# Attention with unnormalised exponentials: the values' result scaled by 1/sum, spread through memory

## The edit

The exponentials are no longer scaled: TensorE transposes them as they are, once all pieces of a unit are there. The inverses of a pair's eight row sums (two heads, four row tiles) are taken in one operation when all five units are done, turned by a small TensorE transpose through a ring bank to eight rows of 128, copied to SBUF by VectorE, stored to memory and loaded back by two transfers that give every partition the 512 inverses of a head. VectorE multiplies the values' result by them into SBUF, ScalarE takes the high part of that, and GpSimd the low part instead of VectorE. The values' PSUM bank is free after the multiplication, where before it was free after the low part. SyncE's queue waits for each pair's rows and for its store to land, in order with its other work; in batch 0 the transfers of pairs 0 and 1 stand before the 136 fills, those of pair 2 behind them.

```diff
 PIECES = sum(len(u) for u in UNITS)
+HALVES = 2 * NT
 PIECE0 = tuple(sum(len(u) for u in UNITS[:n]) for n in range(NU))
 RING_START = 5
-RING_PER_BATCH = 22
-RING_ROPE = (0, 7, 10, 15)
+RING_PER_BATCH = 26
+RING_ROPE = (0, 8, 12, 18)
 RING_V = 3
-RING_XT = 13
-RING_ROUTER = 18
-
-RING_ROUTER_LAST = 13
-RING_ROUTER_END = 17
+RING_XT = 15
+RING_ROUTER = 21
+
+RING_SUMS = (-1, 7, 11, 17)
+RING_SUMS_LAST = (-1, 7, 11, 15)
+RING_ROUTER_LAST = 16
+RING_SUMS_END = 20
+RING_ROUTER_END = 21
...
         wo_in = probs[:, 0:NH * C // T, :].rearrange("p u (h c) -> p (u h) c", c=C)
         neg_max = sb("neg_max", [P, NU, 2])
-        row_sum = sb("row_sum", [P, NU, 2])
-        row_inv = sb("row_inv", [P, NU, 2])
+        row_sum = sb("row_sum", [P, 2, HALVES])
+        row_inv = sb("row_inv", [P, HALVES])
+        inv_rows = sb("inv_rows", [HALVES, P])
+
+        inv_all = wkv_in[:, 1]
+        o_scaled = wq_in[:, :, T:2 * T]
...
+        def sums_unit(b, p, last):
+            return ring_unit(b, (RING_SUMS_LAST if last else RING_SUMS)[p])
...
-            router_units = RING_PER_BATCH - RING_ROUTER
+            router_units = 4
...
             sp.dma_start(router_w[:], router_wT.rearrange("(k p) e -> p k e", p=P)).then_inc(consts_loaded, 16)
+            def spread_inverses(pair, unit):
+
+                sp.wait_ge(ring_free, unit + 1)
+                sp.dma_start(inverses, inv_rows[:]).then_inc(inv_stored, 16)
+                sp.wait_ge(inv_stored, (pair + 1) * 16)
+                for h in range(2):
+                    sp.dma_start(inv_all[:, h, :],
+                                 inverses[h * NT:(h + 1) * NT, :].rearrange("m q -> (m q)").partition_broadcast(P)
+                                 ).then_inc(inv_loaded[h], 16)
+
             def work(b, first, last):
                 if not last:
                     sp.wait_ge(xn_ready, b + 1)
                     sp.dma_start(x_in[:], rows_of(x_rows, b + 1)).then_inc(x_loaded, 16)
+                if not first:
+                    spread_inverses(b * NP - 1, sums_unit(b, 0, last)[0])
+                spread_inverses(b * NP, sums_unit(b, 1, last)[0])
+                spread_inverses(b * NP + 1, sums_unit(b, 2, last)[0])
                 if not first:
...
                     for n in range(TILES):
                         sp.dma_start(xs[n * P:(n + 1) * P, :], filler[:]).then_inc(xs_filled, 16)
+                spread_inverses(b * NP + 2, sums_unit(b, 3, last)[0])
                 if not first:
                     sp.wait_ge(xn2_ready, b)
                     sp.dma_start(rows_of(xn2_rows, b - 1), xn2_sb).then_inc(xn2_stored, 16)
             batches(sp, work)
+            spread_inverses(B * NP - 1, ring_unit(B - 1, RING_SUMS_END)[0])
             sp.wait_ge(x1_ready, B)
...
             def transposes(b, p, u):
+                pe.wait_ge(exp_ready, b * (NP * NU) + p * NU + u + 1)
+
                 wait_if_any(pe, pT_lo, piece(b, p, u, 0) - 1)
                 for n, (h, i, c0) in enumerate(UNITS[u]):
-                    pe.wait_ge(probs_ready, piece(b, p, u, n))
                     for j in range(i + 1):
                         c = c0 + j * P
                         mm = pe.transpose(t_ps[:, c:c + P], probs[:, u, c:c + P], ident)
                 mm.then_inc(pT_full, 1)
+            def turn_inverses(pair, unit, bank):
+
+                pe.wait_ge(inv_ready, pair + 1)
+                pe.wait_ge(ring_free, unit - 1)
+                pe.transpose(bank[0:HALVES, 0:P], row_inv[:], ident).then_inc(ring_full, 1)
+
             def values(b, p, h):
...
                     pe.wait_ge(ring_free, ring_base(b) + RING_V + NT)
-                wait_if_any(pe, oT_lo, n)
+                wait_if_any(pe, scaled, n)
                 for j in range(NT):
...
                     if before:
                         transposes(pb, pp, 3)
+                        turn_inverses(b * NP + p - 1, *sums_unit(b, p, last))
                     project(0)
...
                     keys = (i + 1) * P
                     ex = act.activation(probs[:, u, c0:c0 + keys], s_ps[(p * NU + u) % 2][:, c0:c0 + keys], ACT.Exp,
-                                        bias=neg_max[:, u, n:n + 1], accum_out=row_sum[:, u, n:n + 1])
+                                        bias=neg_max[:, u, n:n + 1],
+                                        accum_out=row_sum[:, p % 2, h * NT + i:h * NT + i + 1])
                 ex.then_inc(exp_ready, 1)
-
-            def normalise(b, p, u):
-                g = b * (NP * NU) + p * NU + u
-                act.wait_ge(inv_ready, g + 1)
-                for n, (h, i, c0) in enumerate(UNITS[u]):
-                    keys = (i + 1) * P
-                    nm = act.activation(probs[:, u, c0:c0 + keys], probs[:, u, c0:c0 + keys], ACT.Copy,
-                                        scale=row_inv[:, u, n:n + 1])
-                    nm.then_inc(probs_ready, 1)
...
             def oT_high(b, p, h):
                 n = b * NH + 2 * p + h
-                act.wait_ge(o_full, n + 1)
+                act.wait_ge(scaled, n + 1)
                 wait_if_any(act, y_full, n - 1)
-                high_part(oT[:, HI, h, :], o_ps[:]).then_inc(oT_hi, 1)
+                high_part(oT[:, HI, h, :], o_scaled[:, h, :]).then_inc(oT_hi, 1)
...
                         pT_high(pb, pp, 4)
                     exponentials(b, p, 1)
-                    normalise(b, p, 0)
                     if p == 2 and not last:
                         ln_apply(b + 1, (0,))
-                    if before:
-                        oT_high(pb, pp, 0)
                     kq_next(0)
                     if p == 2 and not last:
                         ln_apply(b + 1, (1,))
                     if p == 3 and not first:
                         x2_apply(b - 1, (0, 1))
-                    normalise(b, p, 1)
                     exponentials(b, p, 2)
                     if p == 3 and not first:
                         x2_apply(b - 1, (2, 3))
                     pT_high(b, p, 0)
+                    if before:
+                        oT_high(pb, pp, 0)
                     if p == 1 and not first:
                         y_apply(b - 1, (0, 1))
-                    if before:
-                        oT_high(pb, pp, 1)
                     kq_next(1)
                     if p == 2 and not last:
                         ln_apply(b + 1, (2, 3))
                     if p == 1 and not first:
                         y_apply(b - 1, (2, 3))
-                    normalise(b, p, 2)
+                    if before:
+                        oT_high(pb, pp, 1)
                     pT_high(b, p, 1)
                     exponentials(b, p, 3)
-                    normalise(b, p, 3)
                     v_next(0)
...
                 mx.then_inc(max_ready, 1)
-            def inverse(b, p, u):
-                g = b * (NP * NU) + p * NU + u
-                n = len(UNITS[u])
-                dve.wait_ge(exp_ready, g + 1)
-                dve.reciprocal(row_inv[:, u, 0:n], row_sum[:, u, 0:n]).then_inc(inv_ready, 1)
+            def inverse(b, p):
+
+                dve.wait_ge(exp_ready, b * (NP * NU) + (p + 1) * NU)
+                dve.reciprocal(row_inv[:], row_sum[:, p % 2, :]).then_inc(inv_ready, 1)
+
+            def keep_inverses(unit, bank):
+                dve.wait_ge(ring_full, unit + 1)
+                dve.tensor_scalar(inv_rows[:], bank[0:HALVES, 0:P], 1.0, None, ALU.mult).then_inc(ring_free, 1)
...
                              pT[:, HI, h, 0:i + 1, cols]).then_inc(pT_lo, 1)
-            def oT_low(b, p, h):
+            def scale_values(b, p, h):
                 n = b * NH + 2 * p + h
-                dve.wait_ge(oT_hi, n + 1)
-                low_part(oT[:, LO, h, :], o_ps[:], oT[:, HI, h, :]).then_inc(oT_lo, 1)
+                dve.wait_ge(o_full, n + 1)
+                dve.wait_ge(inv_loaded[h], (b * NP + p + 1) * 16)
+
+                wait_if_any(dve, oT_lo, n - 1)
+                dve.tensor_tensor(o_scaled[:, h, :], o_ps[:], inv_all[:, h, :], ALU.mult).then_inc(scaled, 1)
...
                     if before:
                         pT_low(pb, pp, 3)
+                        keep_inverses(*sums_unit(b, p, last))
                     rotate_next(0, rotate_cos)
                     row_max(b, p, 1)
-                    inverse(b, p, 0)
                     if before:
                         pT_low(pb, pp, 4)
                     if p == 1 and not first:
                         y_statistics(b - 1)
                     rotate_next(0, rotate_sin)
                     rotate_next(1, rotate_cos)
-                    inverse(b, p, 1)
                     if before:
-                        oT_low(pb, pp, 0)
+                        scale_values(pb, pp, 0)
                     row_max(b, p, 2)
                     rotate_next(1, rotate_sin)
                     if p == 0 and not last:
                         ln_statistics(b + 1)
                     if p == 2 and not first:
```

(45 more changed lines are left out.)

## The computation

```python
x = x + layernorm(attention(layernorm(x)))      # B, T, C = 16, 512, 256; 8 query heads, 4 key/value heads of 128
x = x + layernorm(ffn(layernorm(x)))            # shared network plus the top 2 of 8 experts per token

def attention(h):                               # causal, with rotary position embedding on q and k
    ...
    attn = einsum('bhtd,bhsd->bhts', q, k) / sqrt(128)
    attn = where(causal, -inf, attn)
    attn = softmax(attn, axis=-1)
    out = einsum('bhts,bhsd->bhtd', attn, v)
    return out.transpose(0, 2, 1, 3).reshape(b, t, 8 * 128) @ Wo
```

## The kernel as it stood

| | |
|---|---|
| time, median of 3 runs | 2492.7 us (2487.83 to 2494.94) |
| the profiled execution's own time | 2487.42 us |
| its span | 2485.7 us |
| mean granted TensorE clock | 0.975 of full |
| busy, share of the span | TensorE 92%, VectorE 66%, ScalarE 57%, GpSimd 38% |
| ScalarE's scaling of the probabilities (x512) | 267.3 us |
| TensorE's transposes of them (x1280) | 196.8 us |
| GpSimd's two operations per projected head (x192 each) | 249.6 and 247.7 us |
| a 128 KB store or load, issue to landing, median | 1.7 to 2.0 us |
| a 512 KB one | 3.2 to 5.1 us |

### Its profile

One profiled execution on the slowest core, in us unless ns is written; L12 is line 12 of the kernel. 1 busy time (PEld: TensorE's weight loads), 2 busy tenths in 40 slices (PEclk: granted clock), 3 DMA queues, 4 the chain that ended last, 5 costly groups with the idle time before them and its releaser, 6 DMA issues. The chain is left out here.

```text
span 2485.7 us, 46414 instructions
## 1 busy us (share of the span) xinstructions
PE 2274.7 (92%) x13826; PEld 1929.7 (78%) x13827; DVE 1640.3 (66%) x3713; ACT 1409.3 (57%) x3549; POOL 953.0 (38%) x953
## 2 busy tenths in 40 slices
PE   5999999999999999999999859699899999898997
PEld 4877877787887787788778747588788888787786
DVE  6877877777787778778777637433344444376766
ACT  4777777677677677767767633333255555332322
POOL 3444444344444434434443300666300000266663
PEclk9999999999999999999999979899999999899999
DMA  8300110010011001001000021644223333445452
GB/s 287 106 18 17 34 34 17 17 34 17 17 34 32 18 17 34 17 17 34 23 28 9 26 87 45 212 148 143 92 93 104 102 105 102 141 128 172 149 167 96
DMA packets 158372, 184.47 MB, mean 74 GB/s; under 512 B 14193, under 2 KB 143730, under 8 KB 158322
## 3 DMA queue, kind: packets, MB, share of 16 engines
q1 hardware_dynamic: 143730, 141.87, 17.9%
q0 software_dynamic: 14592, 41.96, 5.2%
HBM read 98.32 MB, written 85.46 MB: 74 GB/s over the span
## 5 line engine op out<-in xcount | busy, mean ns | idle before, releaser
L974 PE MATMUL sh_h_ps<-sh_xT,shared_w_split 128*128 128x512 f32 x1536 | 386.4, 403 | 6.1 <-DVE sh_xT L1032 5.9
L855 POOL TENSOR_TENSOR roped<-rope_c,rope_s 128x512 f32<-128x512 f32 x192 | 249.6, 1300 | 359.1 <-DVE rope_s L681 359.1
L860 POOL TENSOR_TENSOR kq<-roped,kq 128x512 fp32r<-128x512 f32 x192 | 247.7, 1290 | 309.9 <-ACT kq L467 309.9
L974 PEld LDWEIGHTS sh_h_ps<-sh_xT,shared_w_split 128*128 128x128 f32 x1536 | 290.8, 195 | 68.8 <-issue 5.9
L319 PE MATMUL s_ps<-kq 128*128 128x512 f32 (+3 forms) x1536 | 327.1, 336 | 9.1 <-POOL kq L860 9.1
L483 ACT ACTIVATE probs<-probs,row_inv 128x512 f32<-128x512 f32 (+3 forms) x512 | 267.3, 562 | 100.1 <-DVE row_inv L649 100.1
L635 DVE TENSOR_TENSOR pT<-t_ps,pT 128x512 fp32r<-128x512 f32 (+3 forms) x512 | 232.5, 485 | 127.2 <-ACT pT L467 125.3
L345 PE MATMUL o_ps<-pT,v_split 128*128 128x512 f32 (+3 forms) x1536 | 274.0, 328 | 22.7 <-DVE oT L635 20.2
L345 PEld LDWEIGHTS o_ps<-pT,v_split 128*128 128x128 f32 x1536 | 239.5, 190 | 70.5 <-DVE oT L635 24.4
L474 ACT ACTIVATE probs<-s_ps,neg_max 128x512 f32<-128x512 f32 (+3 forms) x512 | 267.4, 530 | 4.1 <-DVE neg_max L641 3.6
L467 ACT ACTIVATE pT<-t_ps 128x512 fp32r<-128x512 f32 (+3 forms) x512 | 202.2, 436 | 107.9 <-PE t_ps L331 106.3
(11 more groups left out here) (157 smaller groups left out, 3974.7 us busy)
## 6 DMA issues: line engine op xcount, KB each, us to landing
expert_rows<-filler SPq DMA_DIRECT2D x136, 128.0 KB, 1.9
e_x<-expert_rows SPq DMA_DIRECT2D x136, 128.0 KB, 2.0
expert_results<-e_y SPq DMA_DIRECT2D x136, 128.0 KB, 1.7
x_in<-_attn_hidden_states_dram SPq DMA_DIRECT2D x16, 512.0 KB, 4.3
x_res<-_attn_hidden_states_dram SPq DMA_DIRECT2D x16, 512.0 KB, 4.5
x<-yn SPq DMA_DIRECT2D x16, 512.0 KB, 3.2
xn<-wkv_in SPq DMA_DIRECT2D x16, 512.0 KB, 3.2
sh_x_in<-xn SPq DMA_DIRECT2D x16, 512.0 KB, 5.1
```

Source lines behind the costliest of these rows:

```text
L855: pool.tensor_tensor(roped[:, r, :], rope_c[:, r, :], rope_s[:, r, :], ALU.add).then_inc(rope_sum, 1)
L860: pool.tensor_tensor(kq[:, parity, j, LO, :], roped[:, r, :], kq[:, parity, j, HI, :].bitcast(F32), ALU.subtract).then_inc(kq_lo, 1)
L974: mm = pe.matmul(bank[:], w[:, a, k, m * P:(m + 1) * P], xT[:, c, k, :], start=(n == 0), stop=(n == 3 * KC - 1))
```

## Forecast, written ahead of the run

TensorE, busy 284.39 of 300 us, was taken to set the pace. From 2492.7 us: -12 waits, +13 transposes, +5 small waits, +5 exposed trip, +50 queue, -3 start-up = 2551 us, range 2520 to 2582.

## Measured

Change in run time: +6.6%.

The changed kernel took 2654.93 us as a median of four runs (2649.7 to 2656.9), against 2490.26 us for the kernel before on the same chip: a ratio of 1.0658, 95% interval 1.0631 to 1.0685, so 165 us more. The forecast was 2551 us with a range of 2520 to 2582.

What follows compares the result with a forecast made beforehand.

Steps and rivals of the forecast that it cites:

- The step that failed: In the loop, oT's low parts move to GpSimd at two times 1.29 us a pair, in time it has idle.
- 12 gained: In the loop, a third of TensorE's about 40 us of waits over 16 batches comes back, 12 us.
- 13 for the small transposes: On TensorE, one added small transpose a pair, 64 x 0.2 us = 13 us.
- 5 for waits: In the loop, small waits because the inverses' trip about reaches the end of the first head's values, 5 us.
- The rival to the other side: Fillers stall only 10 us and ScalarE's lightness removes nearly all 40 us of waits and more: 2475 us; faster, 0.06.
- The stop in batch 0: SyncE's 136 zero fills hold the third pair's sums until about 153 us, so VectorE's scaling waits, once about 50 us.
- The trip of the inverses: Store and broadcast load, some 5 us a pair, about reach the moment the first head's values end.
- the quieter memory at the start: Start-up gains perhaps 3 us because memory is quieter.
- the exposed trip: After the last pair, the inverses' trip through memory is exposed, 5 us.

Runs made afterwards that it cites:

- VectorE's 92.1 us batch: The changed kernel with the low part of the scaled result taken by VectorE again instead of GpSimd: 2605.27 us, ratio 1.0458.

## Afterwards

### Why the prediction was wrong

**The change lost 165 us for two reasons, and the larger one was the order of GpSimd's program.** GpSimd took the low part of the first head's result ahead of the rotated sum of the second projected head. That low part waited for ScalarE's high part, which the change had moved further back in ScalarE's program, and ScalarE then waited in order for the rotated sum. (Whether ScalarE's old order alone would have mended as much was not tried.) Forming the sum first, with the very same instructions, brought the kernel from 2654.93 to 2525.0 us: 129.9 us, and the batch from 95.7 to 86.4 us. The second reason is that the 136 zero fills stood in SyncE's queue ahead of the third pair's inverses: issuing them in portions brought 2604.3 us, 50.6 us less. With both edits the kernel takes 2469.03 us, 0.9914 of the kernel before.

**The step that failed: GpSimd would take two times 1.29 us a pair out of time "which it has idle".** The idle time was there (130 of 300 us busy), but an engine's share of idle time says how much work fits and nothing of when that work's input is ready. In the fourth pair GpSimd stood 2.58 us before the low part while the inputs of the sum behind it were complete. The late sum held up ScalarE, which had stood before such sums for 16.5 us in 340 and now stood for 83.8. From there the delay reached TensorE in two ways: through ScalarE, behind whose late copies VectorE's rotations came late, and through GpSimd's second low part, for which the output projection waited up to 2.8 us at a time. With only ScalarE's copy of the sum moved behind the transposes' copy, 64.1 us of the 129.9 came back. Most of the rest is the second way: TensorE then waited 17.6 us in 340 for low parts, against 5.2 with GpSimd's order mended. As that move had lengthened this wait (from 13.2 us), it does not say how much each way carried in the changed kernel. The prediction gave the whole loop +6 us (12 gained, 13 for the small transposes, 5 for waits); the loop's 14 batches cost 8.3 us each in its middle and 114 us in all. The rival to the other side was of no help, as it, too, looked at ScalarE's load and not at who stands before whom.

**The clock made each gap dearer.** The forecast had no term for it in the loop. In 300 us TensorE's idle time grew from 15.6 to 32.75 us. Per batch that is 95.7 x 32.75 / 300 = 10.4 us instead of 4.5, so 5.9 of the 8.3 us. The other 2.4 us is busy time, 85.3 us a batch instead of 82.8; with GpSimd's order mended the same matmuls took 82.4 us, at a granted clock of 1.00 instead of 0.97. So this part is matmuls at the lower clock: after a stretch of 3 us with 0.20 us of matmuls, the granted clock averaged 0.62 over the next 4.5 us.

**The stop in batch 0 was right, in cause and size.** The forecast had the fills start at about 82 us in SyncE's queue and hold the third pair's inverses until about 153 us, and charged 50 us. They started at 80.47, the inverses left at 149.16, VectorE stood 48.4 us before its scaling, and taking the fills out of the way returned 50.6 us.

**The trip of the inverses was rightly taken as small, the gain was taken too small.** In the loop VectorE waited 1.7 us in 340 us for the inverses to land, and the small transpose took 0.27 us a pair. Two further terms came out near nothing: the quieter memory at the start gave no 3 us (the first exponential began at 35.71 us instead of 35.59), and the last batch, with the exposed trip charged at 5 us, took 60.3 us instead of 58.9, only 1.4 more. The forecast had expected the loop, with this term and without the order's, to be 6 us longer. With the order mended it is 1.0 us a batch shorter, and with both edits the kernel is 20 us under the one before: the change's savings were worth more than its added transposes. Of TensorE's waits in the 340 us, the 5.4 us for the transposes' low parts are gone and 5.2 us for GpSimd's low part are new, while the wait for the values' bank, which the change was to free early, only went from 5.0 to 4.7 us. Where the rest of the gain comes from stays open.

**The wide miss.** The range of 2520 to 2582 us rested on one large term, the queue, read well, and on a small term for the loop that had been worked out from TensorE's waits in the trace of before. Those waits tell what can be gained, not what can be lost, when a dependent operation is put into the program of an engine that feeds the critical one.

### What to carry to other kernels

When work moves to an idle engine, follow its program in order and ask at the new place: when is this input ready, and who waits for what stands behind it? Put operations whose inputs come early ahead of one that waits for another engine, most of all where that other engine waits in order for this one's next result. Do the same for DMA queues: a transfer on the way of the computation must not be put behind a bulk of stores that nobody waits for.

### What the runs showed of the hardware

- Engines in order lose by position alone. The same instructions on the same engines, with one rotated sum moved past one low part, differ by 129.9 us of 2654.93. The Trainium skill, "TensorE: Matmul & The Clock Gate", section "Architectural detail: the array is 16× 32×32, not 1× 128×128", says that ScalarE and VectorE are strict FIFO and GpSimd is so for each of its cores; the trace agrees, as GpSimd stood 2.58 us before the low part with the next operation's inputs complete.
- A VectorE subtraction of 128 x 512 took 685 ns with one input in PSUM and no longer, 0.67 to 0.68 us, with both in SBUF, as long as no GpSimd operation of that size was running when it began. When it began 0.12 us into one, it took 1.69 to 1.70 us and GpSimd's kept its 1.26 to 1.27 us; when it began 0.22 to 0.23 us ahead of one, it kept its 0.68 us and GpSimd's took 1.60 us instead of 1.28. The one that began first went on, and the other paid. The Trainium skill, "GPSIMD Engine Reference", section "1. Specifications", says that GpSimd shares its SBUF interfaces with VectorE and that they contend where a VectorE instruction has two SBUF inputs; the 1.70 against 0.68 us agree. How much of VectorE's 92.1 us batch is due to this was not separated.
- Two loads that give all 128 partitions the same 2 KB row, 256 KB each, landed 3.1 to 4.1 us after their issue in the loop (median 3.5), where a 128 KB store or load took 1.7 to 2.0 us. Over the whole kernel the median of these broadcast loads is 3.4 us, against 3.0 us for an ordinary 256 KB load of weights.
